# Mamba phase of a two-layer tower: a third buffer of decays, written two units ahead

**Profiler page.** How to read it: one execution, slowest core, us unless ns; L and a number is a source line. 1 busy time by engine, 2 the same in 40 slices (tenths; PEclk the granted TensorE clock), 3 DMA queues, 4 the chain that set the end, 5 groups by cost and what they waited for, 6 DMA issues and landing times. The chain is left out here.

```text
span 11520.7 us, 139139 instructions
## 1 busy us (share of the span) xinstructions
PE 8918.4 (77%) x45074; PEld 5500.9 (48%) x45281; DVE 5920.0 (51%) x8912; ACT 5434.3 (47%) x9698; POOL 3400.4 (30%) x2514
## 2 busy tenths in 40 slices
PE   5578888888899931677777777777777759999999
PEld 4412222222376620455555555555555546666666
DVE  2266666656322122677677777777777752222222
ACT  1124444444411210666666666666666653333333
POOL 7611100111133045344444444444444430000000
PEclk6579999989866975888888888888888889999999
DMA  2221122222000222000000000000000000000000
GB/s 87 58 36 28 26 34 32 34 34 34 10 18 14 70 66 62 1 4 4 5 4 5 4 5 4 5 4 5 4 5 1 4 22 8 9 7 9 7 9 8
DMA packets 211249, 227.32 MB, mean 20 GB/s; under 512 B 29193, under 2 KB 163505, under 8 KB 210248
## 3 DMA queue, kind: packets, MB, share of 16 engines
q1 hardware_dynamic: 182008, 169.50, 7.0%
q0 software_dynamic: 28672, 50.72, 1.5%
HBM read 139.32 MB, written 88.87 MB: 20 GB/s over the span
## 5 line engine op out<-in xcount | busy, mean ns | idle before, releaser
L1845 ACT ACTIVATE m_weighed<-m_stage,m_ct 128x256 f32<-128x256 f32 x3584 | 1420.9, 480 | 652.3 <-PE m_stage L2104 650.7
L593 ACT ACTIVATE a_pt<-a_score 128x1024 f32<-128x1024 f32 x1024 | 1037.0, 1024 | 1324.6 <-PE a_score L770 1321.3
L1998 DVE TENSOR_TENSOR_SCAN m_hb<-m_da,m_u 128x1024 f32<-128x1024 f32 x640 | 1463.2, 2286 | 362.7 <-ACT m_da L1863 230.2
L656 DVE TENSOR_REDUCE a_tops<-a_work 128x1 f32<-128x512 f32 x2048 | 1278.1, 683 | 430.3 <-PE a_work L743 415.0
L2104 PE MATMUL m_stage<-g_ident,m_hb 128*128 128x128 f32 x7168 | 1180.3, 301 | 205.5 <-ACT m_weighed L1845 149.0
L1974 DVE TENSOR_TENSOR m_u<-m_work,m_dtx 128x1024 f32<-128x1024 f32 x896 | 1102.5, 1231 | 380.0 <-PE m_work L2132 246.5
L2119 PE MATMUL m_y<-g_ident,m_weighed 128*128 128x128 f32 x7168 | 1161.1, 292 | 137.0 <-ACT m_weighed L1845 129.4
L1863 ACT ACTIVATE m_da<-m_dt,m_decay 128x511 f32<-128x511 f32 (+2 forms) x2048 | 1193.3, 673 | 28.2 <-POOL m_dtx L1691 28.2
L2119 PEld LDWEIGHTS m_y<-g_ident,m_weighed 128*128 128x128 f32 x7168 | 910.6, 151 | 487.0 <-ACT m_weighed L1845 231.9
L2104 PEld LDWEIGHTS m_stage<-g_ident,m_hb 128*128 128x128 f32 x7168 | 927.3, 155 | 434.8 <-ACT m_weighed L1845 295.4
L2374 DVE SCALAR_TENSOR_TENSOR t_h<-t_down,t_comb,t_h 128x128 f32<-128x128 f32 x1024 | 288.2, 344 | 1572.3 <-PE t_down L2430 1572.3
(11 more groups left out here) (291 smaller groups left out, 11969.2 us busy)
## 6 DMA issues: line engine op xcount, KB each, us to landing
part_rows<-a_parts SPq DMA_DIRECT2D x32, 768.0 KB, 4.4
a_qs<-part_rows SPq DMA_DIRECT2D x96, 256.0 KB, 8.7
a_ks<-part_rows SPq DMA_DIRECT2D x96, 256.0 KB, 8.3
slots_x<-e_zeros SPq DMA_DIRECT2D x20, 512.0 KB, 4.8
x_rows<-slots_x SPq DMA_DIRECT2D x16, 640.0 KB
slots_y<-x_outs SPq DMA_DIRECT2D x16, 640.0 KB, 4.5
first_layer_out<-g_h SPq DMA_DIRECT2D x16, 512.0 KB, 3.3
m_hl<-first_layer_out SPq DMA_DIRECT2D x16, 512.0 KB, 4.0
```

Of the source, the lines that this page charges most:

```text
L593: nc.scalar.activation(pt[:, s % RING, :], score[s % 2][:], ACT.Exp, scale=HD ** -0.5).then_inc(s_exp, 1)
L656: ins = nc.vector.tensor_reduce(tops[:, c, col:col + 1], work[:, cols], AX_X, ALU.max)
L1845: ins = nc.scalar.activation(weighed[:, i, cut], stage[bank][:, cut], ACT.Copy, scale=ct[s][:, (t0 + t) // P, q:q + 1])
L1998: ins = nc.vector.tensor_tensor_scan(hb[:, r, d, :], da[:, r, d, :], ups[:], 0.0, ALU.mult, ALU.add)
```

**Starting point.**

| what | before |
|---|---|
| median of three runs | 11511.12 us (11504.69 to 11531.71) |
| profiled execution, its own time | 11522.43 us |
| span of its trace | 11520.7 us |
| PE busy | 8918.4 us (77%) |
| DVE busy | 5920.0 us (51%) |
| ACT busy | 5434.3 us (47%) |
| POOL busy | 3400.4 us (30%) |
| mean granted clock of TensorE | 0.86 |

**Task.**

```python
def step(h, inp):
    dt_t, B_t, C_t, x_t = inp
    h = h * jnp.exp(dt_t[:, :, None] * A) + (dt_t * x_t)[:, :, None] * B_t[:, None, :]
    return (h, jnp.einsum('bds,bs->bd', h, C_t))
_, ys = jax.lax.scan(step, h0, (dt, Bm, Cm, xc))   # over time
y = ys + xc * D_skip
return y * jax.nn.silu(z) @ out_w.T
```

**Patch.** The decays get three buffers in place of two, and ScalarE writes in slot u those of unit u + 2, now between the third and the fourth quarter (the call of `decays` stands behind `weigh` of quarter 2; before it stood ahead of it); at the end of a row the buffers of units 24 to 27 are 0, 1, 2, 1, so that the next row begins at 0 again. Two sets are written before the first slot. The buffer of gated y goes from two to one, and its writer waits for one projection later. The loops over a slot's work are written anew with `order` and `feed`: on TensorE the order of the four quarters, of `spread` and of the other work stays, except that in slots with two or more pieces of other work the last `back` comes after all of them and no longer after the second.

```diff
+        DAS = 3
+        DA_AT = [u % DAS for u in range(NU - 4)] + [0, 1, 2, 1]
...
-        yg = sb("yg", [P, 2, DT2 * HALF])
+        yg = sb("yg", [P, DT2 * HALF])
...
-        da = sb("da", [P, 2, DT2, UW])
+        da = sb("da", [P, DAS, DT2, UW])
...
+        def order(uses, full):
+
+            if not full:
+                return [("use", x) for x in uses]
+            turns = [("turned", i) for i in range(QUART)]
+            uses = [("use", x) for x in uses]
+            return turns + uses
...
-                r = u % 2
+                r = DA_AT[u]
                 act.wait_ge(s_dtx, b * 4 + (2, 3, 4)[s])
                 if not begins:
-                    act.wait_ge(s_scan, (n - 1) * DT2)
-                if g > 1 and v < 2:
+                    back = next(x for x in range(1, NU) if DA_AT[u - x] == DA_AT[u])
+                    act.wait_ge(s_scan, (n - (back - 1)) * DT2)
+                if g > 1 and v < DAS:
                     nc.scalar.activation(da[:, r, :, ::wd], zero[:, :, 0:NS[g]], ACT.Copy)
...
-                    for i in range(QUART if full else 0):
-                        if i == 2:
-                            if u + 1 < NU:
-                                decays(b, u + 1, not prev and u == 0)
-                            elif nxt:
-                                decays(b + 1, 0, False)
-                        weigh(n, bank, pu, i)
-                        n, bank = n + 1, 1 - bank
...
+                    for kind, x in order(at[u], full):
+                        if kind == "turned":
+                            weigh(n, bank, pu, x)
+                            if x == 2:
+                                if u + 2 < NU:
+                                    decays(b, u + 2, not prev and u + 2 < DAS)
+                                elif nxt:
+                                    decays(b + 1, u + 2 - NU, False)
+                        else:
+                            consume(n, bank, x, row_of(x, b), not prev and x[:2] not in NEXT_ROW)
...
-                if reused or g > 1:
-                    dve.wait_ge(s_o, b * NSEG + (g - 1))
+                if reused or g > 0:
+                    dve.wait_ge(s_o, b * NSEG + g)
...
-                                ins = nc.vector.tensor_tensor_scan(hb[:, r, d, cut], da[:, r, d, cut], ups[:, cut],
+                                ins = nc.vector.tensor_tensor_scan(hb[:, r, d, cut], da[:, DA_AT[u], d, cut], ups[:, cut],
...
+            def feed(b, u, nxt):
+
+                if u + 1 < NU or nxt:
+                    pe.wait_ge(s_u, (b * NU + (u + 1)) * DT2)
+                    spread(*((b, u + 1) if u + 1 < NU else (b + 1, 0)))
...
+                    for kind, x in order(at[u], full):
+                        if kind == "turned":
+                            turn(n, bank, pu, x)
+                            lag.append((n, pb, pu, x, reused))
+                            if x == 1:
+                                feed(b, u, nxt)
+                            if x > 1:
+                                back(*lag.pop(0))
+                        else:
+                            produce(n, bank, x, row_of(x, b), (1 - k) if x[:2] in NEXT_ROW or x[:2] in PREV_ROW else k, False)
+                            if len(lag) > 1:
+                                back(*lag.pop(0))
```

More of the change, by code:

```diff
@@ L1879, in main @@
                     pu = unit_before(0, u)[1]
-                    for i in range(QUART if full else 0):
-                        if i == 2:
-                            if u + 1 < NU:
-                                decays(b, u + 1, not prev and u == 0)
-                            elif nxt:
-                                decays(b + 1, 0, False)
-                        weigh(n, bank, pu, i)
-                        n, bank = n + 1, 1 - bank
-                    if not full:
-                        decays(b, u + 1, not prev and u == 0)
-                    for use in at[u]:
-                        consume(n, bank, use, row_of(use, b), not prev and use[:2] not in NEXT_ROW)
+                    if not full:
+                        decays(b, u + 2, True)
+                    for kind, x in order(at[u], full):
[8 more added lines that the diff above has]
+                            consume(n, bank, x, row_of(x, b), not prev and x[:2] not in NEXT_ROW)
                         n, bank = n + 1, 1 - bank
@@ L1907, in _ @@
             decays(0, 0, True)
+            decays(0, 1, True)
             batches(main, act)
@@ L1929, in gate_out @@
                 dve.wait_ge(s_silu, sz_no(b, s))
-                if reused or g > 1:
-                    dve.wait_ge(s_o, b * NSEG + (g - 1))
-                nc.vector.tensor_tensor(yg[:, g % 2, 0:DT2 * wd].rearrange("p (d t) -> p d t", d=DT2), yps[:, :, 0:wd],
+                if reused or g > 0:
+                    dve.wait_ge(s_o, b * NSEG + g)
+                nc.vector.tensor_tensor(yg[:, 0:DT2 * wd].rearrange("p (d t) -> p d t", d=DT2), yps[:, :, 0:wd],
                                         sz[s][:, :, t:t + wd], ALU.mult).then_inc(s_post, 1)
@@ L1994, in main @@
                                 cut = slice(m * wd, (m + 1) * wd)
-                                ins = nc.vector.tensor_tensor_scan(hb[:, r, d, cut], da[:, r, d, cut], ups[:, cut],
+                                ins = nc.vector.tensor_tensor_scan(hb[:, r, d, cut], da[:, DA_AT[u], d, cut], ups[:, cut],
                                                                    carry[:, d, q:q + 1], ALU.mult, ALU.add)
                         else:
-                            ins = nc.vector.tensor_tensor_scan(hb[:, r, d, :], da[:, r, d, :], ups[:], 0.0, ALU.mult, ALU.add)
+                            ins = nc.vector.tensor_tensor_scan(hb[:, r, d, :], da[:, DA_AT[u], d, :], ups[:], 0.0, ALU.mult, ALU.add)
                         ins.then_inc(s_scan, 1)
@@ L2084, in produce @@
                     for d in range(DT2):
-                        ins = nc.tensor.matmul(dst[:, 0:wd], out_w[:, x, d, :], yg[:, s % 2, d * wd:(d + 1) * wd],
+                        ins = nc.tensor.matmul(dst[:, 0:wd], out_w[:, x, d, :], yg[:, d * wd:(d + 1) * wd],
                                                start=(d == 0), stop=(d == DT2 - 1))
@@ L2143, in main @@
                         pe.wait_ge(s_scan, (b * NU + u) * DT2)
[L2144 to L2151, removed]
-                    lag = []
[L2153 to L2162, removed]
+                    lag = []
+                    for kind, x in order(at[u], full):
[10 more added lines that the diff above has]
+                                back(*lag.pop(0))
                         n, bank = n + 1, 1 - bank
-                        if lag:
-                            back(*lag.pop(0))
+                    if not full:
+                        feed(b, u, nxt)
                     for one in lag:
```

**Predicted.** The prediction took a ring of TensorE and ScalarE to set the pace, not one engine. Its terms, 23 - 5 - 4 = 14 us a row, 224 us in sixteen, gave 11300 us, range 11130 to 11490 at 8 in 10.

**Outcome.** The edit saved 1.3% of the run time.

| kernel | median of four runs (lowest to highest) | ratio to the kernel before, 95% interval |
|---|---|---|
| before | 11507.91 us (11504.29 to 11531.71) | |
| changed | 11355.45 us (11348.86 to 11359.1) | 0.9866 [0.9854, 0.9879] |

A forecast was written before the change was run, and what follows sets the result against it.

The forecast's parts named there:

- a ring of TensorE and ScalarE: Where the change acts: TensorE turns a quarter, ScalarE weighs it; other work enters a bank only after the third quarter's weighing.
- the prediction's rival: VectorE paces the slots: overlap gains only 5 us a row against costs of 9 to 11, about 11600 us; slower 0.12.
- the overlap: First piece of other work runs beneath the decays: 1 us in some fourteen slots, 2.3 in four, 23 a row.
- the four slots with a later piece of convolution: Slots where a convolution piece, taken as four matmuls of 665 ns, runs beneath the decays: 2.3 us gained in each.
- little of VectorE's wait for decays is on the path: VectorE's removed wait, 164.3 us in eleven rows, 15 a row, gains little, since TensorE follows the ring of TensorE and ScalarE.
- the third quarter's new wait: Third quarter waits for second transpose and spreading, which the decays covered before: a cost of 5 us a row.
- the next row's decays wait for their step sizes: At a row's end, first decays are asked for one slot earlier: ScalarE stalls some 6 us, the projection hides 2.

**Why the prediction was right.**

The forecast was 11300 us, 211 less than before; 11355.45 us was measured, 152.5 less, inside the range of 11130 to 11490 us. The mechanism was right; one cost was mis-sized, and part of the agreement is luck, as said below.

The main cause is the place of the decays. A slot is the time in which TensorE and ScalarE handle the states of one unit, 28 to a row of tokens; other work (projections, convolution, step sizes) shares it. In a slot, ScalarE weighs four quarters of the states and writes one set of decays; before, the decays stood ahead of the third quarter, and TensorE could give the first piece of other work a bank only when that quarter had been weighed. Behind the third quarter, that work runs beneath the decays. With the place alone changed and two buffers kept, the kernel took 11428.42 us, ratio 0.9929 [0.9913, 0.9946]; with three buffers and two units ahead in the old place, and the two waits of ScalarE that this brought taken away (by asking for the next row's step sizes earlier and, in two slots of the 28, writing the decays later), it took 11541.64 us, 1.0028 [1.0018, 1.0038]; with both 11355.45 us, 0.9866 [0.9854, 0.9879]. So the place gives about half of the gain by itself, and the other half needs the third buffer as well. The buffer matters then because the new place delays the decays: with the place alone VectorE waited 693.9 us for them, with both 1.2 us.

Point by point:

- That a ring of TensorE and ScalarE sets the pace, and that other work waited in it for the decays: right for slots with such work. Slot 16, with one piece of convolution and a granted clock of 1.00 before and after, went from 9.93 to 7.64 us once that piece ran beneath the decays. It was not right around slot 12, where VectorE normalises the next row and worked 28.2 us with no gap over 0.04 us (29.2 us in the kernel before): slots 10 and 11 got 3.5 us shorter, slot 12 3.6 us longer. There the prediction's rival, that VectorE sets the pace, came true.
- That the overlap is worth 23 us a row: right as a sum. By slot lengths, from a slot's first transpose to the next slot's, averaged over thirteen rows, the slots that got shorter lost 23.1 us a row in all. In the four slots with a later piece of convolution, forecast at 9.2 us together, it was 10.9 us (slots 3, 14, 15 and 16, each now 7.64 us). Partly this was luck. 3.0 of the 10.9 us are shorter busy time of TensorE, whose mean granted clock in these slots went from 0.92, 0.93, 0.98 and 1.00 to 1.00, and the forecast had no term for a clock. The forecast also took a piece of convolution for four matmuls of 665 ns; the trace has eight for a piece, 5.40 us in slot 3 before. Its 2.3 us a slot, which is what slot 16 gained, held because what runs beneath the decays can be no longer than they are, 2.54 us in slot 3.
- That little of VectorE's wait for decays is on the path: right for the old place, where the kernel without this wait was no faster than before (11541.64 us). With the decays in the new place and two buffers the wait is longer, 693.9 us, and costs something: from the place alone (0.9929) to the whole change (0.9866) lie 0.63% of 11507.91 us, or 72 us. Undoing the late last adding into y, which this difference also holds, left the time at 0.9854 [0.9838, 0.9871].
- That the third quarter's new wait, for the second transpose and the spreading, costs 5 us a row: this is the mis-sized term. The slots that got longer, without slot 26, grew by 9.6 us a row (12.55 - 2.92). Slot 12 alone grew by 3.6 us: 2.5 of them lie ahead of the third quarter, where TensorE waited longer for VectorE, and 1.1 behind it, where the decays are now written; before, they ran while TensorE waited. Slot 2 grew by 1.8 us; its convolution, the first piece of a scale, waits for the fourth quarter too, so that it doesn't run beneath the decays. Slot 22, which has no work to run beneath them, grew by 1.5 us, and slot 27 by 1.3.
- That the next row's decays wait for their step sizes, 6 us a row with 2 hidden: the mechanism was right. ScalarE waited 60.5 us more in fifteen rows, 4.0 us a row, and slot 26 grew by 2.9 us against a forecast of 4. Asking for the step sizes one slot earlier took the wait away and the kernel to 11332.62 us, 22.8 us less, with two other slots longer; the two intervals of the ratio, [0.9825, 0.9858] and [0.9854, 0.9879], just overlap.

The sum was 23 - 5 - 4 = 14 us a row; by the slots it was 23.1 - 9.6 - 2.9 = 10.6, and by the medians 9.5. Both the 23.1 and the 9.6 us hold the 2.5 us that slots 10 and 11 gained and slot 12 gave back. Of the 8.2 us by which slots 2, 12, 22 and 27 grew, 4.3 are idle time of TensorE and 3.9 longer busy time, with mean granted clocks down from 0.94, 0.82, 1.00 and 0.92 to 0.85, 0.70, 0.88 and 0.80. Why slot 27 grew was not tested.

**What to carry to other kernels.**

Where two engines hand banks to each other, ask of every long instruction which release stands behind it in its engine's queue: moving it behind the release that others want can be worth more than taking away the largest wait in the table. Taking away VectorE's wait of 431 us for decays made this kernel no faster by itself (11541.64 us); with the move, which made that wait 693.9 us, taking it away was worth 72 us. Then look for the slots in which the old place hid the instruction under another wait, since these pay for the move, and for those in which a third engine sets the pace, since they give back what their neighbours gained.

The Trainium skill, in "Perfetto Trace Analysis", section "Optimization Strategy", says that a gap which repeats on the engine that should be saturated can mean too few buffers. VectorE's wait for decays repeated like that, 197 times before, though VectorE was not saturated (busy 72% from 5000 to 9000 us). With a third buffer in the old place it went to 1.2 us and the kernel to 1.0028 of its time, so here that buffer count was not what set the time; it came to matter with the move.

**What the runs showed of the hardware.**

The price of an idle stretch was not over when TensorE resumed. Four stretches of the changed kernel, with the granted clock in the column after POOL: slot 12 behind its wait, slot 13 without one, the convolution of slot 3 without a wait, and that of slot 2 behind a wait of 2.78 us:

```profile
7062.30:7066.80 4.50, 4.50 (x21) 4.10 (x19) 4.43 (x5) 3.45 (x7) 4.23 (x2) 0.50 0.02 5
7072.00:7075.00 3.00, 3.00 (x22) 2.44 (x22) 2.72 (x3) 2.98 (x7) 0.00 (x0) 1.00 0.00 0
6965.70:6969.30 3.60, 3.60 (x12) 1.63 (x10) 3.53 (x3) 2.95 (x6) 0.00 (x0) 1.00 0.02 5
6955.00:6961.50 6.50, 6.49 (x8) 2.66 (x9) 4.24 (x3) 0.00 (x0) 5.53 (x6) 0.53 0.00 1
```

Behind the 5.35 us of idle time in slot 12 the granted clock was 0.50, the lower of the two levels (1.2 GHz), and in the next slot 1.00 (2.4 GHz). Eight convolution matmuls took 3.60 us at 1.00 and 6.71 us in slot 2, where the mean was 0.53. The Trainium skill states in "TensorE: Matmul & The Clock Gate", section "What's actually happening", that the throttled clock is the default and that activity releases it; these rows agree. The prediction had no term for the clock.
